# The B and x tiles of a state-space layer and the tiles of its out projection turned by transposing DMAs in place of TensorE

### Which function is being tuned?

```python
xn = layernorm(u)                                  # u: 2 x 8192 x 2048
z, xBC, dt = split(xn @ W_in.T)                    # 4096, 6144, 64 columns
xBC = silu(causal_conv4(xBC))                      # depthwise, 4 taps
x, B, C = split(xBC)                               # 1024, 1024, 4096; x and B repeated 4 times
dt = softplus(dt + dt_bias);  A = -exp(A_log)
# 64 heads of 64 columns, state 128: S_t = exp(dt A) S_(t-1) + dt * B_t x_t ;  y_t = C_t S_t + D x_t
y = rmsnorm_by_128(scan(x, dt, A, B, C, D) * silu(z)) * norm_weight
s = y @ W_out.T
h = silu(H(xn) @ W_gate.T) * (H(xn) @ W_up.T)      # H: signed Hadamard transform, 8192 hidden
g = silu(H(h) @ W_down.T)
return u + s * g
```

### Which lines change?

- The x and B tiles of a prefix pair are turned by two transposing DMAs of SyncE's queue (128x512 each), not by eight transposes of TensorE and a copy on DVE. The turned tiles have three buffers, not two, and the state matmuls come two steps later (9 in place of 7).
- The first four tiles of normalized tokens are turned the other way round: by TensorE (16 transposes each) and two copies on DVE, no longer by DMA. A fourth buffer holds raw tokens, so four loads are issued ahead, and the weight loads wait for the fourth of them.
- The turning of dt's weights uses a PSUM bank of its own.
- The weights of the prefix lie within the strips of XN, so each of the 16 last transposing loads waits for one strip less; in the queue they now stand behind the turns of the last pairs.
- In the scan the x and B tiles of a unit are read turned from DRAM by two transposing DMAs; TensorE's four transposes and DVE's copy go. These loads and those of the decay rows wait until the unit two before is finished.
- In the out projection 15 of 16 blocks are turned by one transposing DMA each and added to u in one DVE operation; the last stays on TensorE.
- Two semaphores of the norm became one.

```diff
-        XNF = XN[:].rearrange("p k t -> p (k t)")
-        WPF = [XNF[:, 2048 * u:2048 * (u + 1)].rearrange("p (k m) -> p k m", k=16) for u in range(16)]
+        WPF = [XN[:, u, 16:16 + TM].rearrange("p (k m) -> p k m", k=16) for u in range(16)]
...
+            LNU.append(sp_("LNU3", [128, DM], F32))
...
-            XTC = [sp_(f"XTC{i}", [128, 2, 4, 128], BF16) for i in range(2)]
+            XTC = [sp_(f"XTC{i}", [128, 2, 4, 128], BF16) for i in range(3)]
...
-            for k in range(3):
+            for k in range(4):
                 ln_load(s, k)
...
-        LAG_TP, LAG_ST = 4, 7
...
         def sp_prefix(s):
-            for k in range(4):
-                ln_turn(s, k)
-                ln_load(s, k + 3)
-            for n in range(NST):
-                if n >= 1 and (n - 1) % 17 in NORM_AT:
+            for k in range(4, 8):
+                ln_load(s, k)
+            for n in range(NST + LAG_TP):
+                P = pair_at(n, LAG_TP - 1)
+                if P is not None:
+                    s.wait_ge(P_SL, 2 * P + 2)
+                    if P >= 3:
+                        s.wait_ge(G_ST, P - 2)
+                    for e in range(2):
+                        s.dma_start_transpose(out=XTC[P % 3][:, e, :, :], in_=XBC[(2 * P + e) % 6][:]
+                                              ).then_inc(G_TD[P % 3], 16)
+                if 1 <= n <= NST and (n - 1) % 17 in NORM_AT:
                     k = ln_tile(n - 1, NORM_AT[(n - 1) % 17])
                     if k is not None:
                         ln_turn(s, k)
-                        ln_load(s, k + 3)
+                        ln_load(s, k + 4)
             wait_turned_ln(s, NLN - 1)
             for k in range(16):
-                s.wait_ge(P_MM, 17 * (NCHP - 1) + 2 + min(k + 1, 15))
+                s.wait_ge(P_MM, 17 * (NCHP - 1) + 2 + k)
                 s.dma_start_transpose(out=XN[:, k:k + 1, 16:16 + TM], in_=xn_scr[:, 128 * k:128 * (k + 1)]
                                       ).then_inc(XN_LD, 16)
             s.wait_ge(XN_LD, 16 * 16)
...
         def pool_prefix(g):
-            g.wait_ge(LN_LD[0], 32)
+            g.wait_ge(LN_LD[3], 16)
...
+            e.wait_ge(G_TD[P % 3], 32 * (P // 3 + 1))
...
-        def pe_pair_tp(t, P):
-            t.wait_ge(P_SL, 2 * P + 2)
-            if P % 8 == 0:
-                t.wait_ge(G_WT, P // 8 + 1)
-            else:
-                t.wait_ge(G_EV, P)
+        def pe_ln(t, k, h):
+            t.wait_ge(LN_NRM, k + 1)
+            if k >= 1:
+                t.wait_ge(LN_EV, 2 * k - 1 + h)
             ins = None
-            for e in range(2):
-                for blk in range(4):
-                    ins = t.transpose(ptb(5)[:, (4 * e + blk) * 128:(4 * e + blk + 1) * 128],
-                                      XBC[(2 * P + e) % 6][:, blk * 128:(blk + 1) * 128], IDENT[:])
-            ins.then_inc(G_TP, 1)
+            for j in range(8):
+                ins = t.transpose(ptb(6 + h)[:, j * 128:(j + 1) * 128],
+                                  LNX[k % 3][:, (8 * h + j) * 128:(8 * h + j + 1) * 128], IDENT[:])
+            ins.then_inc(LN_TP, 1)
...
+            t.wait_ge(G_TD[P % 3], 32 * (P // 3 + 1))
             for blk in range(4):
...
         def pe_prefix(t):
             t.wait_ge(C_ID, 16)
+            for k in range(4):
+                pe_ln(t, k, 0)
+                pe_ln(t, k, 1)
             t.wait_ge(C_PL, 32)
             for n in range(NST + LAG_ST):
                 c, idx = divmod(n, 17)
                 if n < NST:
                     if idx == 0:
-                        wait_turned_ln(t, 5 * c + 2 if c else 3)
+                        if c:
+                            wait_turned_ln(t, 5 * c + 2)
+                        else:
+                            t.wait_ge(LN_EV, 8)
...
-                            t.wait_ge(G_EV, 8 * c)
+                            t.wait_ge(G_WT, c)
                         for blk in range(4):
-                            ins = t.transpose(ptb(5)[:, blk * 64:(blk + 1) * 64], WBFP[:, blk * 128:(blk + 1) * 128],
+                            ins = t.transpose(ptb(6)[:, blk * 64:(blk + 1) * 64], WBFP[:, blk * 128:(blk + 1) * 128],
                                               IDENT[0:64, 0:64])
                         ins.then_inc(DT_TP, 1)
-                if pair_at(n, LAG_TP) is not None:
-                    pe_pair_tp(t, pair_at(n, LAG_TP))
                 if pair_at(n, LAG_ST) is not None:
                     pe_pair_st(t, pair_at(n, LAG_ST))
 
...
-                a.wait_ge(G_TP, u // 2 - 2)
+                a.wait_ge(G_TD[(u // 2) % 3], 32 * (u // 6))
...
+            if k >= 7:
+                v.wait_ge(LN_TD[p], 16 * sum(j % 3 == p for j in range(4, k - 2)))
+            elif k >= 3:
+                v.wait_ge(LN_TP, 2 * (k - 2))
...
+                for h in range(2):
+                    v.wait_ge(LN_TP, 2 * k + h + 1)
+                    v.tensor_copy(XNP[0][:, 8 * h:8 * h + 8, 128 * k:128 * k + 128],
+                                  ptb(6 + h).rearrange("p (j q) -> p j q", j=8)).then_inc(LN_EV, 1)
             dve_ln_var(v, 4)
...
-                P = pair_at(n, LAG_TP)
-                if P is not None:
-                    v.wait_ge(G_TP, P + 1)
-                    if P >= 2:
-                        v.wait_ge(G_ST, P - 1)
-                    v.tensor_copy(XTC[P % 2][:], ptb(5).rearrange("p (e b q) -> p e b q", e=2, b=4)).then_inc(G_EV, 1)
                 P = pair_at(n, LAG_ST)
                 if P is not None:
...
-                s.wait_ge(S_XL[p], 48 * (pr // 2))
-            s.dma_start(out=XBL[p][:, 0:2, :], in_=xbc_scr[256 * q:256 * q + 256, cols]
-                        .rearrange("(x p) t -> p x t", p=128)).then_inc(S_XL[p], 16)
-            s.dma_start(out=XBL[p][:, 2:4, :], in_=xbc_scr[1024 + 256 * q:1280 + 256 * q, cols]
+                s.wait_ge(S_XL[p], 32 * (pr // 2))
+            s.dma_start(out=XBL[p][:], in_=xbc_scr[1024 + 256 * q:1280 + 256 * q, cols]
                         .rearrange("(x p) t -> p x t", p=128)).then_inc(S_XL[p], 16)
             s.dma_start(out=CCB[p][:], in_=xbc_scr[2048 + 1024 * q:3072 + 1024 * q, cols]
                         .rearrange("(x p) t -> p x t", p=128)).then_inc(S_XL[p], 16)
...
-                s.wait_ge(S_LT, w - 1)
+                s.wait_ge(S_Y, 2 * (w - 1))
+            for x in range(2):
+                s.dma_start_transpose(out=XBT[p][:, 2 * x:2 * x + 2, :].rearrange("p (o x) q -> p o (x q)", o=1),
+                                      in_=xbc_scr[1024 * x + 256 * q:1024 * x + 256 * q + 256, 128 * c:128 * c + 128]
+                                      ).then_inc(S_TD[p], 16)
             s.dma_start(out=CSREP[p][:], in_=cs_scr[row:row + 1, :].broadcast_to([128, 2048])).then_inc(S_RC[p], 16)
-            if w >= 2:
-                s.wait_ge(S_Y, 2 * (w - 1))
             s.dma_start(out=ECSREP[p][:], in_=ecs_scr[row:row + 1, :].broadcast_to([128, 2048])).then_inc(S_RE[p], 16)
...
-        def pe_unit_turn(t, w):
-            c, q, pr, csl = unit(w)
-            if w % 2 == 0:
-                t.wait_ge(S_XL[pr % 2], 48 * (pr // 2 + 1))
-            if w >= 1:
-                t.wait_ge(S_TE, w)
-            ins = None
-            for j in range(4):
-                ins = t.transpose(ptb(4)[:, j * 128:(j + 1) * 128], XBL[pr % 2][:, j, csl:csl + 128], IDENT[:])
-            ins.then_inc(S_TP, 1)
-
         def pe_unit_gt(t, w, h):
             c, q, pr, csl = unit(w)
             if 2 * w + h >= 1:
                 t.wait_ge(S_GE, 2 * w + h)
-            t.matmul(PS[5][:, :], XBL[pr % 2][:, 2 + h, csl:csl + 128], CCB[pr % 2][:, 4 * h:4 * h + 4, csl:csl + 128],
+            if w % 2 == 0 and h == 0:
+                t.wait_ge(S_XL[pr % 2], 32 * (pr // 2 + 1))
+            t.matmul(PS[5][:, :], XBL[pr % 2][:, h, csl:csl + 128], CCB[pr % 2][:, 4 * h:4 * h + 4, csl:csl + 128],
                      start=True, stop=True).then_inc(S_GM, 1)
...
+                t.wait_ge(S_TD[w % 2], 32 * (w // 2 + 1))
...
-        def dve_unit_turn(v, w):
-            v.wait_ge(S_TP, w + 1)
-            if w >= 2:
-                v.wait_ge(S_Y, 2 * (w - 1))
-            v.tensor_copy(XBT[w % 2][:], quarter(4)).then_inc(S_TE, 1)
-
...
-            v.wait_ge(S_TE, w + 1)
+            v.wait_ge(S_TD[w % 2], 32 * (w // 2 + 1))
...
         def sp_out(s):
             for m in range(2):
                 sp_gate_load(s, m)
                 sp_u_load(s, m)
-            for m in range(16):
-                if m + 2 < 16:
+            for m in range(17):
+                if m < 15:
                     s.wait_ge(O_SG, 4 * (m + 1))
-                    sp_gate_load(s, m + 2)
-                s.wait_ge(O_AD, 4 * (m + 1))
-                s.dma_start(out=o_main[:, :, m * 128:(m + 1) * 128], in_=OUTF[m % 2][:]).then_inc(O_OUT[m % 2], 16)
-                if m + 2 < 16:
-                    sp_u_load(s, m + 2)
+                    if m + 2 < 16:
+                        sp_gate_load(s, m + 2)
```

(129 more changed lines are left out.)

9 lines of the change are left out of this document (1 added, 8 removed).

### What did one profiled run look like?

The page is one execution under the profiler, slowest core; times in us unless marked ns, Lnnn a source line. Parts: engine busy times, 40 slices in busy tenths (PEclk is TensorE's granted clock), DMA queues, the critical chain, the costliest instruction groups (busy, mean ns, idle before and its releaser), DMA issues.

```text
span 5633.9 us, 78404 instructions; the slowest of 8 cores (5590.4 to 5633.9 us)
## 1 busy us (share of the span) xinstructions
PE 5381.8 (96%) x27745; PEld 2546.5 (45%) x28241; DVE 2521.4 (45%) x2808; ACT 2385.7 (42%) x3577; POOL 675.1 (12%) x806
## 2 busy tenths in 40 slices
PE   3899999899999999999999999999999999999999
PEld 1444444345554444444444444444444444444444
DVE  3677777465661242555555555555532113111111
ACT  4898888233333212433333333343343335332100
POOL 1455555100000000000000000000010000000000
PEclk9999999899999999999999999999999999999999
DMA  8654444533333333445454544554466667658554
GB/s 149 119 108 108 105 110 99 104 75 79 76 77 76 74 75 97 126 130 127 124 133 128 133 121 127 132 129 125 112 186 140 140 142 205 138 139 232 134 127 113
DMA packets 449390, 686.78 MB, mean 122 GB/s; under 512 B 158322, under 2 KB 332146, under 8 KB 428530
## 3 DMA queue, kind: packets, MB, share of 16 engines
q1 hardware_dynamic: 391746, 429.39, 26.8%
q0 software_dynamic: 54576, 251.94, 23.7%
q10 hardware_dynamic: 2688, 0.40, 0.0%
HBM read 706.28 MB, written 143.40 MB: 151 GB/s over the span
## 4 chain that ended last, share of the span: by engine, by line
PE 85%; ACT 4%; issue 4%; DMA 3%; SPq 2%; DVE 1%; ACTq 0%; POOL 0%; DVEq 0%; POOLq 0%
PE ps L736 20%; PE ps L1021 16%; PE ps L1029 15%; PE ps L1361 15%; PE ps L1494 8%; PE ps L472 5%; ACT LNQ L493 1%; SPq L359 1%; PE ps L1035 1%; DMA WD<-wdown_blk 1%; PE ps L1338 1%; PE ps L1000 1%; ACT XBC L509 1%; DMA LNU<-u_pfx 1%; SPq L380 1%
## 5 line engine op out<-in xcount | busy, mean ns | idle before, releaser
L736 PE MATMUL ps<-XN,WB 128*128 128x512 bf16 (+2 forms) x5570 | 1106.6, 360 | 3.4 <-issue 0.2
L1021 PE MATMUL ps<-X,WGT 128*128 128x512 bf16 x3995 | 916.8, 381 | 17.7 <-issue 7.1
L1029 PE MATMUL ps<-X,WUP 128*128 128x512 bf16 x4016 | 919.0, 379 | 4.2
L736 PEld LDWEIGHTS ps<-XN,WB 128*128 128x128 bf16 x5632 | 550.6, 98 | 556.7 <-issue 0.4
L472 PE MATMUL ps<-XNP,XN 128*128 128x512 bf16 x3001 | 707.2, 387 | 22.9 <-DMA XN<-win_blk 18.9
L1205 DVE SCALAR_TENSOR_TENSOR HPB<-ps,WUS,GTT 128x512 bf16<-128x512 f32 x256 | 192.1, 750 | 965.1 <-PE ps L1035 962.3
L1029 PEld LDWEIGHTS ps<-X,WUP 128*128 128x128 bf16 x4096 | 400.8, 98 | 483.3
L1021 PEld LDWEIGHTS ps<-X,WGT 128*128 128x128 bf16 x4096 | 391.3, 98 | 476.1 <-issue 15.0
L1361 PE MATMUL ps<-X2A,WD 128*128 128x512 bf16 x2010 | 474.3, 382 | 12.2 <-DMA WD<-wdown_blk 7.5
L472 PEld LDWEIGHTS ps<-XNP,XN 128*128 128x128 bf16 x3072 | 302.0, 100 | 381.6 <-issue 52.7
L610 DVE SCALAR_TENSOR_TENSOR ps<-RAW,CONVW,ps 128x512 f32<-128x512 bf16 x576 | 433.6, 753 | 76.3 <-ACT ps L544 33.7
(11 more groups left out here) (176 smaller groups left out, 5543.7 us busy)
## 6 DMA issues: line engine op xcount, KB each, us to landing
CSREP<-cs_scr SPq DMA_DIRECT2D x64, 1024.0 KB, 5.2
WD<-wdown_blk POOLq DMA_DIRECT2D x32, 2048.0 KB, 15.3
LNU<-u_pfx SPq DMA_DIRECT2D x48, 1024.0 KB, 6.3
WB<-win_blk POOLq DMA_DIRECT2D x80, 512.0 KB, 5.2
WGT<-wgate_blk POOLq DMA_DIRECT2D x64, 512.0 KB, 6.3
WUP<-wup_blk POOLq DMA_DIRECT2D x64, 512.0 KB, 6.3
ECSREP<-ecs_scr SPq DMA_DIRECT2D x64, 512.0 KB, 5.2
h_scr<-H1T SPq DMA_DIRECT2D x63, 512.0 KB, 3.2
```

The costliest lines, as they stand in the source:

```text
L736: ins = t.matmul(PS[n % 4][:, 0:w], WB[(i - 1) % 3][:, k, :], XN[:, k, 12 + o:12 + o + w], start=(k == 0), stop=(k == 15))
L1021: ins = t.matmul(PS[bank_g(n)][:, :], WGT[p][:, k, :], X1[:, k, cols], start=(k == 0), stop=(k == 15))
L1029: ins = t.matmul(PS[bank_u(n)][:, :], WUP[p][:, k, :], X1[:, k, cols], start=(k == 0), stop=(k == 15))
```

### How long did it take before?

| | before |
|---|---|
| median of 3 runs | 5626.69 us (5619.38 to 5632.02) |
| the profiled execution | 5635.43 us, span 5633.9 us on the slowest core (5590.4 to 5633.9 us) |
| busy, share of the span: TensorE (PE) | 5381.8 us, 96% |
| VectorE (DVE), ScalarE (ACT), GpSimd (POOL) | 2521.4 us (45%), 2385.7 us (42%), 675.1 us (12%) |
| from 180 to 990 us of the span: PE, ACT, DVE, POOL busy | 761.57, 723.15, 628.12, 446.57 of 810 us |
| from 0 to 40 us: PE busy | 0.00 us |
| the chain that ended last: PE, ACT, DMA, SyncE's queue (SPq) | 85%, 4%, 3%, 2% |

### What did the forecast say?

TensorE was taken to bound nearly the whole span until another engine limits, ScalarE in the prefix. Terms -45, -40, -14, -13, +12 and +4 us summed to -96 us: 5530 us, 5490 to 5580 us in 8 of 10 cases.

### Faster or slower?

Faster: a run takes 0.81% less time than it did.

The kernel after takes 5581.53 us as a median of 4 runs, against 5626.05 us before: a ratio of 0.9919, 95% interval 0.9897 to 0.9941. The other runs of the kernel after took 5572.59 to 5589.65 us. It was forecast at 5530 us, 5490 to 5580 us. So the change is faster, but by 44.5 us where 96 were forecast.

What follows compares the result with a forecast made beforehand.

Steps and rivals of the forecast that it cites:

- The start: Start of prefix: TensorE turning the first tiles, four loads ahead; first projection at about 33 us, some waiting stays; -45 us.
- The later chunks of the prefix: Prefix pairs: transposes and dt's weight waits go; TensorE gains nearly 80 us, ScalarE becomes the bound; -40 us.
- The end of the prefix: Barrier after the prefix: the 16 last transposing loads stand behind the last pairs' turns, TensorE waits; +12 us.
- The scan: Scan's 64 units: four TensorE transposes each, at 0.22 us, replaced by transposing DMAs; -14 us.
- The out projection: Out projection: 60 quarters turned by DMA, -13 us; the last two output blocks stored together, +4 us.
- The way to a slower kernel: Prefix: SyncE's queue stalls at turns, 4 us more on each of 96 pairs, +380 us, 5900 us; slower 0.04.

### Why was the prediction right in direction and wrong in size?

The kernel became faster by 44.5 us (5626.05 to 5581.53) where 96 us were forecast. As a mean of the cores 52.9 us were gained. The largest part is dt's own bank with the later state matmuls: the eleven later chunks of the prefix took 34.7 us less, and with the pairs turned by TensorE again (all else of the change kept) 26.4 of those 34.7 us stayed. The scan gave 14.7 us, the new start 13.6 net, the out projection 11.7; 22.0 were lost at the end of the prefix. The shortfall lies at the two ends of the prefix. The main cause is that TensorE started 39.4 us earlier but the weight loads only some 10 us (their first at 20 us, not 30), so that it caught up with the transfers and the first chunk took 25.8 us more; there the first turning DMA, issued beside the weight loads, held SyncE's queue for 38.70 us. The second cause is that the pairs' turns by DMA cost more at the two ends than they save between them: with them back on TensorE the kernel took 5552.69 us.

- **The start, forecast at -45 us: the step that failed.** The forecast counted the gain at TensorE's first projection, and allowed "some waiting" after it. The projection did come at 39.3 us and not at 78.7 (33 was estimated), but the first chunk grew from 79.7 to 105.5 us. What counts is when the second chunk starts: 158.4 us before, 144.8 us after, 13.6 us gained and not 45. In the first chunk TensorE waits 35.4 us as a mean of the cores (10.0 before), 25.0 of them for weights and 10.2 for the first pairs. In the kernel after the DMA engines' busy share is 0.82 and 0.91 in the first two stretches of 20 us and 0.95 to 1.21 in the next six. Three changes of order (tile turns later, weights ahead of GpSimd's pairs, no turn beside a weight load) moved the first chunk by +4.6, -4.4 and +0.4 us and left TensorE's waits in it at 37.7, 33.3 and 38.2 us: the wait changes its name, from weights to pairs, and hardly its length. Taking turns away helps: with the pairs on TensorE the first chunk took 9.7 us less and TensorE waited 26.1 us in it. Most of this rest is a queue held at its head: the load of the next raw tokens stands behind a tile's turn of 40.82 us, ScalarE waits 24.2 us for it (mean of the cores) and TensorE 19.4 us for ScalarE. So it is shown that the first chunk waits for transfers, and that none of the three orders cures it. How much of the wait is the held queue and how much the full DMA engines is not separated: tile turns later and all weights first were never run together. In the forecast the wait for turned tokens was taken as the cause of the idle start; in truth 11 of the 16 weight blocks were issued during it, by 60 us, so that it was largely shared with a transfer that has to happen anyway.
- **The later chunks of the prefix, forecast at -40 us: right in mechanism and near in size (-34.7 us).** The forecast said that TensorE would gain more than ScalarE can follow and that ScalarE becomes the bound. TensorE's busy time in the eleven chunks fell by 37.8 us (763.6 to 725.8, means of the cores), and ScalarE's waits fell from 45.5 to 17.6 us of 775.8 us. TensorE's waits stayed near 46 us but changed their place: those for dt's weights (33.3 us) are gone, and 42.0 us at the state matmuls came (12.3 before), for DVE's sums and GpSimd's products. What the forecast had wrong is the share of its two parts: the pairs' DMA turns brought 8.3 us, though TensorE was busy 25.8 us less with them than without (751.6 to 725.8). The other 26.4 us stay without them, with ScalarE's waits at 23.1 us, since the wait for dt's weights is gone in both. Between dt's own bank and the later state matmuls the gain was not separated by a run. TensorE's granted clock went with its waits on one core: 0.99 there before, 0.98 after, 1.00 with the pairs on TensorE; in a stretch of 20 us where TensorE stood still the rows show 0.50, the lower of its two levels (1.2 and 2.4 GHz).
- **The end of the prefix, forecast at +12 us: the mechanism right, the size too small (+22.0 us).** The 16 last transposing loads take 45 us before and 46.64 after; they began 11 us ahead of the last strip's end and now begin 10 us behind it, since six turns of the last pairs (13 us on the queue) stand ahead of them. With four loads moved ahead of each of the last three pairs the stretch fell from 57.9 to 50.2 us, with the pairs on TensorE to 38.5. The forecast counted the shift to the last silu, but not that the queue would reach the turns of the last pairs late and then need 13 us for them.
- **The scan, forecast at -14 us: right (-14.7 us).** The estimate was 0.22 us for four transposes, 64 times. TensorE's busy time in the stage fell by 14.8 us as a mean of the cores, and its waits stayed the same (11.4 and 11.1 us), so the turned loads delay nothing there.
- **The out projection, forecast at -13 and +4 us: right (-11.7 us).** The late store cost less: from the end of the last matmul on the weights of this stage to the end of the span 12.8 us, against 11.3 before.
- **The way to a slower kernel** (SyncE's queue stalling at every pair) came at the start alone, with 38.70 us for one tile's turn. Later it did not: the turns' time on the queue has a median of 1.27 us with the longest at 4.8 us between 200 and 900 us.

The Trainium skill, page "VectorE: DVE Perf Modes", section "The three transpose paths", gives 390 ns for a 128x128 bf16 transpose on TensorE and 1309 ns for one by DMA, and in "Rules for kernel authors" advises TensorE where a PSUM destination will do. The order of the two agrees with these runs; for TensorE between other matmuls the trace shows less, 0.44 us for eight, 55 ns each, and a pair's tile of four blocks had a median of 5.8 us from issue to landing. In the prefix a DVE copy out of PSUM was to be had (DVE busy 79% of that stretch), so by that advice the pairs would have stayed on TensorE, as the run with them there bears out.

### What carries over to other kernels?

Before a wait for one transfer is counted as a gain, look at what else was being moved in that time: if the DMA engines' share is near 1, the transfer that was shared with it becomes the next wait, and the gain is to be read where the stream of work next depends on all of them, here the start of the second chunk. A transpose taken off TensorE is worth its time between neighbours (55 ns here), not its busy time; against it stand the DMA engines' time for the turn and its place in an ordered queue, which pay off where transfers are sparse (scan, out projection) and not where loads, turns and stores share the queue. What goes into an in-order queue near a barrier is paid by what stands behind it, and a slow transfer at the head of a queue also holds loads that a third engine needs. Before a bound is named from one core's rows, look at the others: core 4 alone hid here that ScalarE had run out of slack.

### What did the runs show of the hardware?

- A transposing DMA occupies the DMA engines far beyond its bytes. From 212 to 861 us on core 4 the share is 0.88, 63 us of a 72 us chunk; before it was 0.52 of 73 us, 38 us. With the pairs on TensorE and all else as after it was 0.61 of 71 us, 44 us. By these rows the 16 pair tiles of 128 KB added per chunk took an estimated 1.2 us (against the kernel with the pairs on TensorE) to 1.6 us (against the kernel before) of all 16 engines each, some 82 to 106 GB/s; the longer times of other packets beside them are counted in. The 16 last transposing loads, 512 KB each, held SyncE's queue for 46.64 us, 180 GB/s. The Trainium skill, page "Advanced Engine Details and Errata", section "X-Bar Transpose (TRN2)", calls such DMAs as fast as regular ones and expects 350 to 400 GB/s; these traces don't agree, and their numbers decide here.
- Some 10 to 15 us pass again and again in which the engines are busy at a share near 1 and yet move next to nothing. Stretches of the kernel after, core 4, in the first and in the third chunk; the columns are the stretch, its length, busy time and instructions of PE, PEld, DVE, ACT and POOL, granted clock, DMA busy share, GB/s:

```profile
64.00:76.00 12.00, 3.75 (x18) 1.49 (x16) 6.45 (x10) 9.28 (x18) 0.00 (x0) 0.76 1.13 14
235.00:239.00 4.00, 3.70 (x21) 1.57 (x19) 3.42 (x5) 3.90 (x8) 4.00 (x5) 1.00 1.30 198
239.00:254.00 15.00, 13.74 (x63) 5.87 (x62) 10.27 (x17) 14.29 (x29) 0.79 (x1) 1.00 1.07 25
```

  From 66 to 77 us 27 packets of 4 KB took 6.3 us each, against 0.4 us from 20 to 40 us. It needs no turn: in a kernel whose turns all waited until the weights had landed, the slices from 66.4 to 76.6 us show 7 to 27 GB/s, and the weights' queue alone takes 102% of the 16 engines' time from 58 to 82 us. In eleven of the twelve chunks after, and in all twelve before (slowest core of each; mostly shorter there), a group of packets of over 2.5 us begins within 3 us of the first packets of one small transfer; a few other groups do not. The transfer is the store of a chunk's 64 decays from ScalarE's queue in packets of 4 bytes (issued at 57.46 us in the first chunk, its packets at 61.6 to 63.7 us, the slow ones from 63.5 us):

```profile
57.46 0.51 ACTq L582 DMA_DIRECT2D dcc_scr<-DCC  x1
```

  In the kernel whose turns waited, this store of 0.2 KB took 17.0 us to land in the first chunk. Whether the store causes the spell or only meets it no run here tests, and the spell's cause stays open.
